# Vision tower block on one core: gate weights on GpSimd, norm statistics of two chunks at once, a fold by matmul, nine experts on VectorE, and a new order of work

## The chip, the cores and the metric

One core of a Trainium2 chip runs the whole program. The metric is the device time of one execution in microseconds (us); less is better.

## What is computed

Four images of 56x56 pixels with 64 channels go through one transformer layer. The reference, cut down:

```python
def tower(x, cls_tok, ...):
    h = window_attention(x)             # 4x4 windows, shifted by 2, 8 heads of 8, softmax, output projection
    h = concat([cls_tok, h])            # 3137 tokens per image
    h = h + retention(layernorm(h))     # rotary Q and K, (Q K^T * decay) V
    h = h + moe(layernorm(h))
    return h

def moe(x):                             # 16 experts, 64 -> 128 -> 64
    logits = x @ gate_w + gate_b
    vals, ids = top_k(logits, 2)
    weight = softmax(vals)
    y = x + sum_k weight_k * (relu(x @ w1[id_k] + b1[id_k]) @ w2[id_k] + b2[id_k])
    return (y - mean(y)) / sqrt(var(y) + 1e-5) * gamma + beta
```

All 16 experts are computed for all tokens, and each expert's hidden values are multiplied by a gate row that is zero where the expert was not chosen.

## The kernel before

The 12,544 image tokens are cut into 28 blocks of 448 (8 image rows). A block is 4 chunks of 112 tokens; block 0 is the class token alone, one chunk. Each engine has one long queue, and all engines are kept apart by semaphores that are written out by hand. The loop `run` goes over slots; a slot has 128 steps. The tables `PE_AT`, `ACT_AT`, `DVE_AT`, `POOL_AT` and `SP_AT` give each piece of a block a number: number divided by 128 says how many slots after the block's first the piece stands, the remainder says where within the slot. So in each slot every engine works on about six blocks at once, each in another phase, in the order of the remainders. The numbers set only the order on an engine; what an engine really waits for are semaphores.

A block passes through these phases:

- window attention: `w_project_qk`, `w_project_v` on TensorE; copies to SBUF by ScalarE; `w_expand_k` moves K by 8 small transfers into head order; `w_store_v` writes V to HBM and `w_spread_v` reads it back by 8 small transfers into `v_heads`, behind the semaphore `v_stored`; `w_scores`, softmax (VectorE reductions, GpSimd subtraction and product, ScalarE exponential), `w_turn_probs`, `w_values`, `w_project_out`
- first norm: `norm_stats` on VectorE (four `bn_stats`, four `bn_aggr`), `inverse_root` on GpSimd, `norm_apply` (`r_norm1`) on ScalarE, then `r_turn_xn` on TensorE
- retention: `r_project_qk`, `r_rotate`, `r_scores`, `r_state`, `r_output_near`, `r_output_far`
- second norm and gate: `r_gate`, `r_top` and `r_ids` on VectorE, `r_diff` on GpSimd, `r_gate_exp` on ScalarE, `r_weights` on GpSimd (with a power of -1), `r_gates` on VectorE, `r_turn_gates`; `r_store_gates` writes the gates to HBM and `r_spread_gates` reads them back, broadcast to 128 partitions, in four groups of four experts (`gate_rows`, 896 KB a group in SBUF)
- experts: `e_up` writes one of two PSUM banks in turn; an even expert is taken by VectorE in one instruction (bias, maximum, times gate row), an odd one by ScalarE (relu) and then GpSimd (times gate row). `e_down` takes two experts at a time. `e_up` of expert e waits until expert e-2 has been taken out of its bank
- the end of a block: `e_total` copies the PSUM sum, whose upper and lower 64 rows are two halves of the result; `e_fold` transposes it on TensorE into 128 columns a chunk, and `e_residual` on VectorE adds the two halves and the residual in two instructions; third norm, `e_finish`, `store`

The `free(...)` calls make TensorE wait until a PSUM bank that several phases share has been read. fp32 matmuls take two MATMUL records each in the trace; transposes and matmuls on the rounded fp32r parts take one.

Of the kernel before, what the change touches and what calls it, by code (L numbers as in the profile page):

```python
# [8 lines left out]
F32R = mybir.dt.float32r  # L9
# [15 lines left out]
CT = 2 * SIDE  # L25
# [19 lines left out]
ACT_AT = dict(x=6, k=31, q=23, v=71, exp=142, probs=157, values=166, out=190, norm1=204, xn=231, move_k=275,  # L45
              kt=288, rv=286, norm2=365, x2=397, exp_gate=412, gates=450, relu=(529, 537, 546, 551, 576, 587,
              589, 635), total=655, norm3=686)
DVE_AT = dict(v=58, rv=284, softmax=61, normalise=92, stats1=174, xn=191, rotate=197, mask=253, state=289,
              residual=309, stats2=316, x2=333, top=353, ids=414, gates=426, gated=(479, 497, 541, 548, 557,
              569, 574, 580), added=615, stats3=634)  # L50
POOL_AT = dict(x=0, shift=100, normalise=142, root1=181, rotate=260, root2=348, base=468, diff=403, weights=413,
               gated=(536, 537, 553, 554, 589, 619, 620, 638), root3=678, finish=683)
# [6 lines left out]
RELU_EVERY = 2  # L59
RELU_EXPERTS = EXPERTS // RELU_EVERY  # L60
DVE_EXPERTS = EXPERTS - RELU_EXPERTS

# [30 lines left out]
def relu_expert(e):  # L93

    return e % RELU_EVERY == RELU_EVERY - 1


def build_tower(nc, I, y, v_hbm, gates_hbm):
    ctx = ExitStack()
    with ctx:  # L100
# [11 lines left out]
        for group, parts in PACKED.items():  # L112
# [39 lines left out]
        ln_beta = views["beta"]  # L152
        half_power = sb("half_power", [CT, CHUNKS])
        minus_one = sb("minus_one", [CT, CHUNKS])
# [24 lines left out]
        stats, mean_var, var_eps, mean_neg, rstd, shift = (  # L179
            [sb(f"{name}{k}", shape) for k in range(3)]  # L180
            for name, shape in (("stats", [CT, CHUNKS, 6]), ("mean_var", [CT, CHUNKS, 2]), ("var_eps", [CT, CHUNKS]),
                                ("mean_neg", [CT, CHUNKS]), ("rstd", [CT, CHUNKS]), ("shift", [CT, CHUNKS])))
# [21 lines left out]
        top_w = sb("top_w", [CT, 2, CHUNKS])  # L204
        one_hot = sb("one_hot", [CT, 2, CHUNKS, EXPERTS])
        gates_a = sb("gates_a", [CT, 2, CHUNKS, EXPERTS])
# [52 lines left out]
        stats_done, var_ready, pool_chain, shift_ready = (  # L259
            [sem(f"{name}{k}") for k in range(3)]  # L260
            for name in ("stats_done", "var_ready", "pool_chain", "shift_ready"))
# [29 lines left out]
        chain_weights = sem("chain_weights")  # L291
# [3 lines left out]
        weights_ready = sem("weights_ready")  # L295
# [13 lines left out]
        chain_added = sem("chain_added")  # L309
# [32 lines left out]
        def taken(n, e):  # L342


            if relu_expert(e):
                return relu_done, RELU_EXPERTS * n + e // RELU_EVERY + 1
            return gated_dve, DVE_EXPERTS * n + e - e // RELU_EVERY + 1

        def gated(n, e):


            if relu_expert(e):
                return gated_pool, RELU_EXPERTS * n + e // RELU_EVERY + 1
            return taken(n, e)
# [14 lines left out]
        SETUP_WINDOW, SETUP_RETENTION, SETUP_EXPERTS, SETUP_BIAS = 8, 14, 17 + DVE_EXPERTS, 20 + DVE_EXPERTS  # L369
# [10 lines left out]
        def _(sp):  # L380
# [52 lines left out]
            def r_spread_gates(n, g):  # L433
                if n:
                    sp.wait_ge(gated_dve, DVE_EXPERTS * (n - 1) + (g + 1) * (GROUP - GROUP // RELU_EVERY))
                    sp.wait_ge(gated_pool, RELU_EXPERTS * (n - 1) + (g + 1) * GROUP // RELU_EVERY)
# [36 lines left out]
        def _(pe):  # L473
# [3 lines left out]
            def w_project_qk(n):  # L477
# [4 lines left out]
                free(pe, n, ((rot_ready,), 2, 0, 1), ((gates_split_ready,), 4, 0, 1), ((k_copied,), 1, 1, 2))  # L482
# [5 lines left out]
            def w_project_v(n):  # L488
                pe.wait_ge(x_ready, n)
                if n == 1:  # L490
                    pe.wait_ge(setup, SETUP_WINDOW)
                free(pe, n, ((h1_ready,), 1, 1, 1),
                     ((k_dec_ready,), 2, 0, 1),
                     ((top_ready,), 3, 0, 1),
                     ((rot_ready,), 2, 0, 1),
                     ((v_copied,), 1, 1, 1))
# [6 lines left out]
            def w_scores(n):  # L503
# [3 lines left out]
                free(pe, n, ((att_t_ready,), 1, 1, 2),  # L507
                     ((probs_t_ready,), 1, 1, 1),
                     ((x2_split_ready,), 3, 0, 1),
                     ((max_ready,), 1, 1, 1))  # L510
# [8 lines left out]
            def w_turn_probs(n):  # L519
                pe.wait_ge(probs_ready, n)  # L520
                free(pe, n, ((x2_split_ready,), 2, 0, 1),
                     ((max_ready,), 0, 1, 1),
                     ((att_t_ready,), 1, 1, 2),
                     ((probs_t_ready,), 1, 1, 1))
# [959 lines left out]
```

## Time and the profile before

| | |
|---|---|
| median of 3 runs | 856.0 us (850.01, 856.0, 860.01) |
| the profiled execution | 861.68 us |
| its span, first to last instruction | 859.9 us |
| around the span | 1.8 us |
| mean granted TensorE clock | 0.955 of full speed |
| busy: TensorE, VectorE, ScalarE, GpSimd | 791.4, 572.6, 516.0, 620.5 us |

The profiled execution is 5.7 us above the median. Matmuls overlap, so TensorE's busy time counts a pipeline's tail as well, and the distance between two starts says more than a duration. "Idle before" in brackets is the time in which the engine had nothing under way, and what ended it; "issue" stands for a release that the profile does not show.

### The profile page before, as it was taken

The page shows a single profiled execution, that of the slowest core. Times are in us where ns is not written, and L with a number is a line of the kernel's source. Part 1 is how long each engine was busy: PE and PEld are TensorE (multiplying, and loading weights), DVE is VectorE, ACT ScalarE, POOL GpSimd, SP SyncE. Part 2 cuts the span into 40 slices and gives each one's busy share as a digit, 9 for nine tenths or more (in the row PEclk, how much of TensorE's full clock was granted, in tenths as well). Part 3 has the DMA queues.
Part 4 walks back from the last instruction along what each step waited for, and adds up shares of the span by engine and source line. Part 5 has one row for each costly group of instructions (what it writes and reads, how often), then busy time and mean ns, then how long its engine had stood idle before and what let it go on. Part 6 is the DMA issues. An engine that isn't in the chain of part 4 may idle for free.

```text
span 859.9 us, 21071 instructions
## 1 busy us (share of the span) xinstructions
PE 791.4 (92%) x6723; PEld 569.9 (66%) x6723; DVE 572.6 (67%) x2023; ACT 516.0 (60%) x1141; POOL 620.5 (72%) x914
## 2 busy tenths in 40 slices
PE   1698999999999999999999998999999999999884
PEld 1587877667776677766777666666776667776442
DVE  3434477774787777867777675677777777787641
ACT  2325366764676676766666665666767667665342
POOL 3324478776888877888778885778788787887574
PEclk9975699998999999999999998999999999999998
DMA  2514455655456555565545644565445665455440
GB/s 68 130 30 93 150 175 142 207 157 179 121 183 202 160 161 142 161 202 160 175 132 156 203 157 108 151 182 179 154 125 185 171 190 160 120 169 179 178 179 11
DMA packets 153133, 130.82 MB, mean 152 GB/s; under 512 B 126657, under 2 KB 137409, under 8 KB 152897
## 3 DMA queue, kind: packets, MB, share of 16 engines
q1 hardware_dynamic: 153024, 129.49, 50.1%
q8 instruction: 55, 0.90, 0.4%
q14 instruction: 54, 0.43, 0.1%
HBM read 118.97 MB, written 7.26 MB: 147 GB/s over the span
## 4 chain that ended last, share of the span: by engine, by line
PE 77%; ACT 8%; issue 4%; POOL 2%; DVE 2%; ACTq 0%; POOLq 0%; DVEq 0%
PE up L731 21%; PE down L738 16%; PE bank L547 6%; ACT xn L867 5%; PE bank L568 3%; PE bank L625 3%; PE bank L515 3%; PE bank L594 3%; PE bank L666 3%; PE bank L560 3%; PE bank L656 3%; ACT hidden L940 2%; PE bank L640 2%; PE bank L698 2%; PE bank L689 2%
## 5 line engine op out<-in xcount | busy, mean ns | idle before, releaser
L1355 POOL TENSOR_TENSOR hidden<-hidden,gate_rows 128x448 f32<-128x448 f32 (+1 forms) x232 | 258.1, 1123 | 68.2 <-ACT hidden L940 67.7
L1218 DVE SCALAR_TENSOR_TENSOR hidden<-up,up_bias_neg,gate_rows 128x448 f32<-128x448 f32 (+1 forms) x232 | 154.7, 667 | 72.2 <-PE up L731 70.9
L731 PE MATMUL up<-x_split,up_wh 128*128 128x448 f32 (+1 forms) x464 | 195.3, 421 | 5.2 <-DVE hidden L1218 3.5
L940 ACT ACTIVATE hidden<-up,packed_experts 128x448 f32<-128x448 f32 (+1 forms) x232 | 143.7, 619 | 80.3 <-PE up L731 79.0
L738 PE MATMUL down<-hidden,packed_experts 128*64 128x448 f32 (+1 forms) x928 | 190.8, 543 | 0.4 <-POOL hidden L1355 0.4
L731 PE MATMUL up<-x_split,up_wl 128*128 128x448 f32 (+1 forms) x464 | 172.8, 372 | 0.0
L731 PEld LDWEIGHTS up<-x_split,up_wh 128*128 128x128 f32 x464 | 90.4, 195 | 57.7 <-issue 41.5
L738 PEld LDWEIGHTS down<-hidden,packed_experts 128*64 128x64 f32 x928 | 59.2, 138 | 86.5 <-issue 81.8
L1318 POOL TENSOR_TENSOR mean_neg<-mean_var,minus_one 112x4 f32<-112x4 f32 (+1 forms) x87 | 17.6, 202 | 108.3 <-DVE mean_var L1087 108.2
L731 PEld LDWEIGHTS up<-x_split,up_wl 128*128 128x128 f32 x464 | 91.0, 196 | 3.6
L1320 POOL TENSOR_TENSOR rstd<-var_eps,half_power 112x4 f32<-112x4 f32 (+1 forms) x87 | 88.0, 1012 | 6.8
L547 PEld LDWEIGHTS bank<-probs_t,v_heads 128*64 128x64 f32 x1568 | 54.7, 153 | 17.4 <-issue 16.7
L547 PE MATMUL bank<-probs_t,v_heads 128*64 128x16 f32 x1568 | 57.2, 219 | 8.7 <-issue 8.3
L932 ACT ACTIVATE gates_split<-bank 32x448 fp32r<-32x448 f32 (+1 forms) x29 | 15.2, 524 | 70.8 <-PE down L738 70.8
L1056 DVE TENSOR_TENSOR v_tok<-bank,v_tok 112x256 f32<-112x256 f32 x28 | 11.9, 424 | 65.7 <-ACT v_tok L831 65.7
L851 ACT ACTIVATE att_t<-bank,packed_window 64x224 f32<-64x224 f32 x56 | 24.9, 444 | 39.1 <-PE bank L547 38.4
L867 ACT ACTIVATE xn<-h,shift,rstd 112x128 f32<-112x128 f32 x113 | 46.3, 479 | 2.4 <-POOL shift L1321 2.3
L946 ACT ACTIVATE total<-down 128x448 f32<-128x448 f32 (+1 forms) x29 | 15.5, 534 | 53.5 <-PE down L738 53.5
L867 ACT ACTIVATE x<-h,shift,rstd 112x128 f32<-112x128 f32 x113 | 46.6, 483 | 1.3 <-POOL shift L1321 1.1
L1141 DVE SCALAR_TENSOR_TENSOR state<-state,bank 64x64 f32<-64x64 f32 x108 | 22.9, 212 | 36.1 <-PE bank L640 33.2
L867 ACT ACTIVATE normed<-res,shift,rstd 112x64 f32<-112x64 f32 x113 | 40.3, 428 | 6.7 <-POOL shift L1321 6.7
L515 PE MATMUL bank<-k_heads,q_zero 128*32 128x128 f32 x896 | 33.4, 295 | 9.9 <-DMA k_heads<-k_sb 7.6
(143 smaller groups left out, 1612.2 us busy)
## 6 DMA issues: line engine op xcount, KB each, us to landing
gate_rows<-gates_hbm SPq DMA_DIRECT2D x112, 896.0 KB, 5.4
x_in<-in_x SPq DMA_DIRECT2D x56, 112.0 KB, 2.7
k_heads<-k_sb SPq DMA_DIRECT2D x224, 14.0 KB, 2.3
v_heads<-v_hbm SPq DMA_DIRECT2D x224, 14.0 KB, 2.6
v_hbm<-v_tok SPq DMA_DIRECT2D x28, 112.0 KB, 6.2
rotary<-in_rotary SPq DMA_DIRECT2D x7, 448.0 KB, 3.9
out_y<-h SPq DMA_DIRECT2D x28, 112.0 KB, 2.1
packed_experts<-in_experts SPq DMA_DIRECT2D x1, 1640.0 KB, 9.1
```

The costliest lines, as they stand in the source:

```text
L515: last = mm(out[32 * c:32 * c + 32, g * 128:(g + 1) * 128], q_zero[:, p].rearrange("p w q -> p (w q)"), k_heads[:, :, p], start=True, stop ...
L547: last = mm(out, v_heads[:, k, 2 * odd + wr].rearrange("p h d -> p (h d)"), probs_t[:, col:col + QUERIES], start=True, stop=True)
L560: last = mm(out[0:CT, c * EMB:(c + 1) * EMB], att_t[:, c * CT:(c + 1) * CT], out_w[:], start=True, stop=True)
L568: last = pe.transpose(out[:, c * CT:(c + 1) * CT], src[:, c].rearrange("p a n -> p (a n)"), ident[0:CT, 0:CT])
L594: last = mm(out[:, 0:width(n)], r_w[s][:, 2 * k:2 * k + 2].rearrange("p a b -> p (a b)"), xn_split[:, 0:width(n)], start=(s == 0), stop=(s ...
L731: last = mm(up_ps[e % 2][:, 0:width(n)], up_w[s][:, e], x2_split[n % 2][:, 0:width(n)], start=(s == 0), stop=(s == 1))
L738: last = mm(down_ps[64 * half:64 * half + 64, 0:width(n)], down_w[:, e], hidden[:, (EXPERTS * n + e) % HIDDEN_BUFS, 0:width(n)], start=Fal ...
L867: last = A(out[:, c], broadcast(src[:, c], 1, 2) if twice else src[:, c], ACT.Identity, bias=shift[k][:, c:c + 1], scale=rstd[k][:, c:c + 1])
L940: A(hidden[:, (EXPERTS * n + e) % HIDDEN_BUFS, 0:width(n)], up_ps[e % 2][:, 0:width(n)], ACT.Relu, bias=up_bias[:, e:e + 1]).then_inc(relu ...
L1218: dve.scalar_tensor_tensor(hidden[:, (EXPERTS * n + e) % HIDDEN_BUFS, 0:w], up_ps[e % 2][:, 0:w], up_bias_neg[:, e:e + 1], gate_rows[:, e, ...
L1320: ch(TT(rstd[k][:, 0:C], var_eps[k][:, 0:C], half_power[:, 0:C], ALU.pow))
L1355: TT(middle, middle, gate_rows[:, e, 0:w], ALU.mult).then_inc(gated_pool, 1)
```

## The change

1. `r_gates` moves to GpSimd. `r_weights` with its power of -1 goes. VectorE takes a reciprocal of the denominator (`r_inverse`), and GpSimd builds gates = (one_hot0 + one_hot1 * exp) * inverse, rounded part and rest, in five instructions.
2. `norm_stats`: one `bn_stats` reads two chunks interleaved, so that its even and odd statistics are those of one chunk each. `bn_aggr` goes, and with it one wait of VectorE; GpSimd scales mean and sum of squares by one product over 8 numbers in place of one over 4, and waits for it.
3. `e_fold` becomes a matmul with a 128x64 matrix of two stacked identities, which adds the two halves; `e_residual` is one instruction.
4. VectorE takes nine experts (0, 2, 4, 6, 7, 9, 11, 13, 15), ScalarE with GpSimd seven (1, 3, 5, 8, 10, 12, 14).
5. The order on every engine is new, and so is which phase uses which of the five shared PSUM banks. The other matmuls are the same.

```diff
-PE_AT = dict(qk=30, v=84, scores=96, probs=175, values=(179, 180), out=198, xn=243, rqk=263, rv=296,
-             rscores=304, state=309, near=325, far=334, x2=400, gate=411, turned=465, open=578, up=(529, 540,
-             553, 558, 561, 562, 566, 576, 583, 584, 597, 600, 619, 626, 645, 646), down=(614, 615, 616, 635,
-             638, 658, 665, 666), fold=677)
+PE_AT = dict(qk=41, v=87, scores=119, probs=155, values=(174, 180), out=212, xn=252, rqk=274, rv=282,
+             rscores=322, state=352, near=376, far=379, x2=406, gate=427, turned=483, open=554, up=(529, 535,
+             549, 552, 556, 557, 590, 593, 604, 614, 626, 633, 634, 637, 639, 652), down=(562, 605, 648, 650,
+             651, 659, 660, 661), fold=676)
+ACT_AT = dict(x=0, k=19, q=31, v=53, exp=126, probs=141, values=166, out=176, norm1=201, xn=233, move_k=276,
+              kt=302, rv=267, norm2=385, x2=388, exp_gate=417, gates=444, relu=(522, 530, 536, 568, 583, 594,
+              604), total=642, norm3=685)
+DVE_AT = dict(v=43, rv=255, softmax=73, normalise=100, stats1=151, xn=226, rotate=235, mask=278, state=305,
+              residual=343, stats2=344, x2=365, top=381, ids=384, inverse=396, gated=(492, 494, 510, 525, 533,
+              567, 598, 606, 615), added=629, stats3=630)
+POOL_AT = dict(x=9, shift=110, normalise=138, root1=179, rotate=271, root2=379, base=478, diff=402,
+               denominator=413, gates=422, gated=(528, 549, 582, 607, 615, 632, 648), root3=657, finish=681)
-SP_AT = dict(x=45, k=37, v_out=69, v=95, gates_out=425, gates=(433, 436, 459, 516), store=682)
-BANK = dict(qk=4, v=3, scores=0, probs=0, values=0, out=3, xn=2, rq=3, rk=4, rv=1, state=1, ret=2, x2=0, gate=3,
-            turned=4, fold=2, kt=3, rscores=2)
+SP_AT = dict(x=51, k=5, v_out=77, v=113, gates_out=424, gates=(436, 491, 513, 542), store=677)
+BANK = dict(qk=0, v=0, scores=1, probs=2, values=3, out=3, xn=1, rq=0, rk=3, rv=4, state=4, ret=3, x2=1, gate=1,
+            turned=2, fold=3, kt=1, rscores=2)
...
+RELU = (1, 3, 5, 8, 10, 12, 14)
+GATED = tuple(e for e in range(EXPERTS) if e not in RELU)
...
             def e_fold(n):
...
-                    last = pe.transpose(out[0:CT, c * 128:(c + 1) * 128], total[:, c * CT:(c + 1) * CT], ident[:])
+                    last = mm(out[0:CT, c * EMB:(c + 1) * EMB], total[:, c * CT:(c + 1) * CT], fold_w[:], start=True, stop=True)
...
             def norm_stats(src, k, n):
-                for c in range(chunks(n)):
-                    ins = dve.bn_stats(stats[k][:, c], src[:, c])
-                ins.then_inc(stats_done[k], 1)
-                dve.wait_ge(stats_done[k], n + 1)
                 if n:
                     dve.wait_ge(shift_ready[k], n)
-                for c in range(chunks(n)):
-                    ins = dve.bn_aggr(mean_var[k][:, c], stats[k][:, c])
-                ins.then_inc(var_ready[k], 1)
+                    pairs = [src[:, c:c + 2].rearrange("p c d -> p d c") for c in range(0, CHUNKS, 2)]
+                else:
+                    pairs = [broadcast(src[:, 0], 2, 2)]
+                for i, pair in enumerate(pairs):
+                    ins = dve.bn_stats(stats[k][:, 2 * i:2 * i + 2].rearrange("p c s -> p (c s)"), pair)
+                ins.then_inc(stats_ready[k], 1)
...
+            def r_gates(n):                      # on GpSimd
+                ch = link(pool, chain_gates, n, 3)
+                pool.wait_ge(one_hot_ready, n + 1)
+                pool.wait_ge(top_inv_ready, n + 1)
...
+                inverse = broadcast(top_inv[:, 0:C], 2, EXPERTS)
+                ch(TT(gates_mix[:, 0:C], one_hot[:, 1, 0:C], broadcast(top_exp[:, 0:C], 2, EXPERTS), ALU.mult))
+                ch(TT(gates_mix[:, 0:C], one_hot[:, 0, 0:C], gates_mix[:, 0:C], ALU.add))
+                TT(gates[:, 0:C, 0].bitcast(F32R), gates_mix[:, 0:C], inverse, ALU.mult)
+                ch(TT(gates[:, 0:C, 4], gates_mix[:, 0:C], inverse, ALU.mult))
+                TT(gates[:, 0:C, 1].bitcast(F32R), gates[:, 0:C, 4], gates[:, 0:C, 0], ALU.subtract).then_inc(gates_ready, 1)
```

## Rows read from the trace of the kernel before

**Rows 1.** The page, busy time by engine: us, share of the span, instructions.
```profile
PE 791.4 (92%) x6723; PEld 569.9 (66%) x6723; DVE 572.6 (67%) x2023; ACT 516.0 (60%) x1141; POOL 620.5 (72%) x914
```

**Rows 2.** The chain that ended last, around the end of one period: start, us, what.
```profile
449.63 1.55 ACT xn L867 x4
```

**Rows 3.** TensorE in order of time: start us, us, line, out<-in, count [idle before].
```profile
125.64 0.60 PE L568 MATMUL bank<-packed_window,xn 112*128 112x112 f32 x4 [0.44 <-ACT xn L867]
...
437.06 0.37 PE L731 MATMUL up<-x_split,up_wh 128*128 128x448 f32 x1
437.26 0.37 PE L731 MATMUL up<-x_split,up_wl 128*128 128x448 f32 x1
437.56 1.81 PE L547 MATMUL bank<-probs_t,v_heads 128*64 128x16 f32 x56
...
450.42 0.37 PE L731 MATMUL up<-x_split,up_wl 128*128 128x448 f32 x1
451.23 0.60 PE L568 MATMUL bank<-packed_window,xn 112*128 112x112 f32 x4 [0.44 <-ACT xn L867]
...
520.21 3.18 PE L547 MATMUL bank<-probs_t,v_heads 128*64 128x16 f32 x56 [1.98 <-issue]
...
754.16 0.60 PE L568 MATMUL bank<-packed_window,xn 112*128 112x112 f32 x4 [0.44 <-ACT xn L867]
```

**Rows 4.** Busy time in three stretches, each one period; PEclk is the granted clock.
```profile
478.58:505.20 26.62, 26.18 (x236) 18.77 (x237) 19.93 (x71) 18.12 (x41) 21.59 (x32) 1.00 0.55 164
505.20:536.50 31.30, 28.89 (x236) 21.26 (x237) 18.73 (x71) 18.14 (x41) 21.57 (x32) 0.89 0.46 136
...
179.84:211.32 31.48, 29.31 (x236) 21.63 (x236) 18.88 (x72) 18.17 (x41) 21.59 (x32) 0.89 0.53 161
```

**Rows 5.** SyncE's queue in order of time.
```profile
421.21 2.22 SPq L439 DMA_DIRECT2D gate_rows<-gates_hbm  x2
423.48 0.42 SPq L411 DMA_DIRECT2D v_hbm<-v_tok  x1
...
429.90 5.25 SPq L422 DMA_DIRECT2D v_heads<-v_hbm  x8
```

**Rows 6.** DMA issues, whole run: count, KB each, median us to landing.
```profile
gate_rows<-gates_hbm SPq DMA_DIRECT2D x112, 896.0 KB, 5.4
...
v_heads<-v_hbm SPq DMA_DIRECT2D x224, 14.0 KB, 2.6
v_hbm<-v_tok SPq DMA_DIRECT2D x28, 112.0 KB, 6.2
```

**Rows 7.** Groups by line, whole run: count, busy us, mean ns, idle before.
```profile
L1355 POOL TENSOR_TENSOR hidden<-hidden,gate_rows 128x448 f32<-128x448 f32 (+1 forms) x232 | 258.1, 1123 | 68.2 <-ACT hidden L940 67.7 <-issue 0.2
L1218 DVE SCALAR_TENSOR_TENSOR hidden<-up,up_bias_neg,gate_rows 128x448 f32<-128x448 f32 (+1 forms) x232 | 154.7, 667 | 72.2 <-PE up L731 70.9
...
L1087 DVE BATCH_NORM_AGGREGATE mean_var<-stats 112x2 f32<-112x6 f32 x339 | 32.4, 157 | 3.0
...
L1338 POOL TENSOR_TENSOR top_w<-top_den,minus_one 112x4 f32<-112x4 f32 (+1 forms) x29 | 29.1, 1004 | 2.3
L656 PE MATMUL bank<-v,att 112*112 112x64 f32 x226 | 28.4, 272 | 0.0
L1204 DVE TENSOR_TENSOR gates<-gates_a 112x64 f32<-112x64 f32 (+1 forms) x29 | 26.8, 924 | 1.0
L1364 POOL TENSOR_TENSOR h<-normed,packed_experts 112x256 f32<-112x256 f32 (+1 forms) x29 | 21.0, 723 | 6.0 <-ACT normed L867 5.9
L1068 DVE TENSOR_REDUCE row_max<-logits 128x32 f32<-128x512 f32 x28 | 19.2, 686 | 1.0
L1321 POOL TENSOR_TENSOR shift<-mean_neg,rstd 112x4 f32<-112x4 f32 (+1 forms) x87 | 17.6, 202 | 6.8
...
L752 PE MATMUL bank<-packed_window,total 128*112 128x128 f32 x113 | 17.2, 273 | 0.7 <-ACT total L946 0.6
...
L1081 DVE BATCH_NORM_STATS2 stats<-res 112x6 f32<-112x64 f32 x113 | 16.9, 211 | 0.0
```

More of the change, by code:

```diff
@@ L48 @@
[L48 to L52, printed above, removed]
-SP_AT = dict(x=45, k=37, v_out=69, v=95, gates_out=425, gates=(433, 436, 459, 516), store=682)
@@ L258, in build_tower @@
         h1_ready = sem("h1_ready")
-        stats_done, var_ready, pool_chain, shift_ready = (
-            [sem(f"{name}{k}") for k in range(3)]
-            for name in ("stats_done", "var_ready", "pool_chain", "shift_ready"))
+        stats_ready, pool_chain, shift_ready = (
+            [sem(f"{name}{k}") for k in range(3)] for name in ("stats_ready", "pool_chain", "shift_ready"))
         xn_ready = sem("xn_ready")
@@ L1214, in e_gated @@
                     dve.wait_ge(down_done, COUPLES * (n - 1) + (e - HIDDEN_BUFS + EXPERTS) // 2 + 1)
-                if e % GROUP == 0:
+                if e == next(x for x in GATED if x // GROUP == e // GROUP):
                     dve.wait_ge(gate_rows_in[e // GROUP], 16 * n + 16)
@@ L1221, in e_residual @@
             def e_residual(n):
-                ch = link(dve, chain_added, n, 1)
                 dve.wait_ge(moe_folded, n + 1)
@@ L1225, in e_residual @@
                     dve.wait_ge(normed3_ready, n)
-                out = bank[BANK["fold"]][0:CT, 0:chunks(n) * 128].rearrange("p (c s n) -> p c s n", s=2, n=EMB)
                 C = chunks(n)
-                ch(TT(res[:, 0:C], out[:, :, 0], x2[n % 4][:, 0:C, 0], ALU.add))
-                TT(res[:, 0:C], out[:, :, 1], res[:, 0:C], ALU.add).then_inc(moe_added, 1)
+                TT(res[:, 0:C], bank[BANK["fold"]][0:CT, 0:C * EMB].rearrange("p (c n) -> p c n", n=EMB), x2[n % 4][:, 0:C, 0],
+                   ALU.add).then_inc(moe_added, 1)
             def e_norm3_stats(n):
@@ L1253, in slot @@
                     for n in at(DVE_AT["ids"]): r_ids(n)
-                    for n in at(DVE_AT["gates"]): r_gates(n)
+                    for n in at(DVE_AT["inverse"]): r_inverse(n)
                     for i in range(DVE_EXPERTS):
-                        for n in at(DVE_AT["gated"][i]): e_gated(n, i + i // (RELU_EVERY - 1))
+                        for n in at(DVE_AT["gated"][i]): e_gated(n, GATED[i])
                     for n in at(DVE_AT["added"]): e_residual(n)
@@ L1309, in inverse_root @@
             def inverse_root(n, k, applied):
-                ch = link(pool, pool_chain[k], n, 2)
-                pool.wait_ge(var_ready[k], n + 1)
+                ch = link(pool, pool_chain[k], n, 3)
+                pool.wait_ge(stats_ready[k], n + 1)
                 if n == 0:
@@ L1380, in slot @@
                     for n in at(POOL_AT["diff"]): r_diff(n)
-                    for n in at(POOL_AT["weights"]): r_weights(n)
+                    for n in at(POOL_AT["denominator"]): r_denominator(n)
+                    for n in at(POOL_AT["gates"]): r_gates(n)
                     for k in range(RELU_EXPERTS):
-                        for n in at(POOL_AT["gated"][k]): e_gated(n, RELU_EVERY * k + RELU_EVERY - 1)
+                        for n in at(POOL_AT["gated"][k]): e_gated(n, RELU[k])
                     for n in at(POOL_AT["root3"]): inverse_root(n, 2, normed3_ready)
```

171 lines of the change are left out of this document (80 added, 91 removed).

## The prediction

> **What bounds the kernel now.** I read the busy times first: TensorE is busy for 92% of the span, GpSimd for 72%, VectorE for 67% [rows 1]. A share is an average, so next comes the length of a period. Take the same matmul of each block, the first of `r_turn_xn`, in TensorE's order of time: it starts at 125.64 us and 23 periods later at 754.16 [rows 3], so 628.52 us or 27.33 us a period. An undisturbed period takes 26.62, a disturbed one up to 31.48 [rows 4]. So 23 x 26.62 = 612.3 are plain work and 16.2 us are disturbance; what is left of the span, some 231 us, is filling and draining.
>
> In a plain period TensorE has one gap. The last wide matmul starts at 450.42, and the next work at 451.23, 0.81 us later, where two wide matmuls back to back are 0.20 apart (437.06 to 437.26) [rows 3]. So 0.61 us of 26.62 are lost, each period, and the bracket names ScalarE's `r_norm1`. The chain of waits agrees: it leaves TensorE there for ScalarE, whose four norm instructions start at 449.63 and take 1.55 us [rows 2]. Everything else in the period is TensorE at work.
>
> The disturbances have one place: `w_values`. At 520.21 it starts after 1.98 us without a named release [rows 3]; it needs `v_heads`, which comes by transfer. In SyncE's queue V is written at 423.48, behind two gate-row transfers issued at 421.21; the eight reads follow at 429.90 and take 5.25 us to issue [rows 5], and each lands 2.6 us later [rows 6]: 429.90 + 5.25 + 2.6 = 437.75, while TensorE gets to `w_values` at 437.56 [rows 3]. The slack is nothing, so any late landing stops TensorE. Two of these stops are followed by a stretch at a lower granted clock (mean 0.89 of full over the period [rows 4], full being 2.4 GHz): 31.30 - 26.62 = 4.68 us lost for a stop of 1.98. So TensorE's amount of work, its 0.61 us gap and the late V are what a change can move; freeing VectorE or GpSimd counts only through these.
>
> **Fold by matmul.** Four transposes a block go; the row has 17.2 us for 113, so 0.61 us a block. Four fp32 matmuls of 64 columns on 112-column weights come; the nearest row is `r_output_near`, 28.4 us for 226 records, so 8 x 0.126 = 1.01 us a block [rows 7]. TensorE works 0.40 us a block longer (bounds 0 and 0.45, from the same row at other neighbours). This stands on the path. For it VectorE saves one of two instructions, which is off the path except at the very end.
>
> A rule of the Trainium skill speaks against this edit, too. The rows show two records and 0.25 us for an fp32 matmul of 64 columns against 0.15 for a transpose of 128 [rows 7]. FP8 and Floating Point Precision, section TensorE Precision Notes, says that a true fp32 product takes four passes through the array. By that alone an estimate is 4 x 64 against 128 column times, at 2.4 GHz 0.05 us more a chunk or 0.21 a block instead of 0.40; the total would be 5 us lower. The rows agree in direction.
>
> **New order on TensorE.** Wide work next to narrow work costs extra: from the last wide matmul to `w_values` it is 0.30 us (437.26 to 437.56), against 0.20 between wide ones [rows 3]. The old order has nine wide runs of up-projections and three runs of down-projections. The new one has nine and four, `down` 0 splits the two halves of `w_values`, and the narrow pieces have other neighbours. I count about three more such joints at 0.1 us: +0.3 us a period (bounds 0 and 0.5).
>
> **The gap.** Laid end to end by the new table, TensorE has 8.1 us between the start of `w_project_out` and `r_turn_xn`. In that time ScalarE must copy h1 (0.4), VectorE take statistics, GpSimd do the root (two products of 0.2, a sum of 0.2, the power of 1.0) and ScalarE norm (1.55 [rows 2]), behind `r_evac_gates` and two relus. In the old order ScalarE's copy of the gates waited there for the first down-projection; now `down` 0 stands 12 us earlier. Adding durations I get the norm done 1.1 us before TensorE wants it. So the 0.61 us go. Next late is VectorE (a rival, below). Per period: 26.62 - 0.61 + 0.40 + 0.30 = 26.71, over 24 periods +2 us. TensorE's order gives and takes about the same.
>
> **V's way through memory.** In the new SyncE order V is written behind one gate-row transfer instead of two, and `w_values` comes 14.8 us after the write instead of 14.1 (423.48 to 437.56 [rows 3, 5]). A gate-row transfer is 896 KB and lands in 5.4 us, V's write in 6.2 [rows 6], mostly the queue ahead of it; with one ahead I take 4.5 to 5 (bounds 3 and 6.2). The reads then start some 1.3 us earlier, with 0.7 us more room: 2 us of slack where there was none. The stop of 1.98 would just fit. Bounds of what is won: 0 and 16.2. I take 13, all but some 3. The next in line are K's transfers, with about 2 us.
>
> **GpSimd.** It gives up one expert product (1.12 us a block) and the power with its neighbours (1.0 + 0.2), and gets five products over 64 numbers. Between 0.20 us for 4 numbers and 0.72 for 256, a straight line gives 0.32 for 64 [rows 7], so 1.6 us and three short waits: 1.9 (bounds 1.0 and 3.6). The third link in each of three roots adds 0.25. Sum: about -0.2 us a block of 21.6 busy [rows 4]; it isn't the bound.
>
> **VectorE.** Gates leave: the sum over 64 numbers alone takes 0.92 us [rows 7]; with its neighbours some 2.1 us a block. The three aggregations a block go (32.4 us over the run, 1.1 us a block). The statistics are half as many instructions on twice the numbers: four took 16.9 / 29 = 0.58 us; I take 0.43 (bounds 0.29 and 0.9, the strided read being unseen). One more expert costs 0.67, a reciprocal 0.2. Sum about -3 us a block. None of it is on the path in a plain period; hidden by TensorE it is worth nothing there.
>
> That sum of 64 numbers takes 0.92 us where the product over 256 numbers on GpSimd takes 0.72 [rows 7] and VectorE's own much larger reduction over 512 takes 0.69: VectorE was held up, beside GpSimd's products. SBUF — State Buffer, section SBUF: two separate sides, says that VectorE with two SBUF inputs and a GpSimd instruction take turns on one pair of ports, whole instructions at a time. By it the moved gates cost GpSimd no more than the line above, and would cost up to 0.7 us each if they met VectorE's instructions of that kind, of which few stay.
>
> **Ends of the run.** Draining, the last block's way is serial: one residual instruction (0.4) and aggregation (0.4) less, 0.1 for the fold more, so -1 us with the gates' shorter way. Filling, K of the next block is projected after `w_turn_probs` instead of before, which I price at +1 us (bounds -2 and +4).
>
> **Sum**, against the profiled execution: 861.7 + 2 (periods) - 13 (V in time) - 1 + 1 (ends) = 850.7. The median of the runs shown is 5.7 us lower, 856.0; that execution had more disturbance than the middle one, so about 10 us of disturbance are in the median. Without any, the old order would take 861.7 - 16.2 = 845.5; the new one 845.5 + 2 + some 1 to 3 left = 848.5 to 850.5. I forecast 849.0 us, 0.8% below the median. A measurement of this kernel can hardly tell less than 1% from no change: the three runs lie 1.2% apart.
>
> **Rivals.**
> (a) The joints cost nothing and the fold hides: the period falls to 26.62 - 0.61 + 0.1 = 26.1, 24 x 0.5 = 12 us, and V is in time: 845.5 - 12 = 834 to 842, say 840. For it speaks that fold and gate row are narrow already; against it the measured 0.40. Chance 0.22.
> (b) VectorE becomes late, slower than before. After `w_scores` VectorE does two softmax instructions (0.69 each [rows 7]) and expert 11 (0.67), 2.05 us and 0.2 of latency, before `up` 13 may write its bank. TensorE has `near`, `up` 11 and 12, `far` and `xn` in between, 3.0 us: slack 0.75 us. If VectorE comes to the softmax over 0.75 us late (state chain and expert 9 stand right ahead, and relus on ScalarE wait in the same way), each further us costs a us a period. From 0.35 us of stop it eats the gain; at 0.8 us the time is 849 + 24 x 0.8 = 868. Chance 0.13.
> (c) V's way is no shorter: the write lands 6 us after its issue as before, TensorE keeps its stops: 856 + 2 = 858. For it: landing times vary with all traffic, which the change doesn't lower. Chance 0.17.
> (d) The forecast, 845 to 855, has 0.48.
>
> The range reaches from 838, in (a), to 862, above (c), and leaves out most of (b) and the low end of (a). Faster by over 1% means under 847.4: (a) and a quarter of (d), 0.37. Slower by over 1%, over 864.6: most of (b), 0.10. Between: 0.53.
>
> **What would show it.** A plain period of 26.6 to 26.8 us and no wait on `r_norm1` before `r_turn_xn`; `w_values` without "issue" stops; the fold group at 28 us for 226 records; GpSimd's gates at 0.3 us an instruction; no period at a low clock. Wrong would be: waits of `up` on VectorE's hidden in every period, or a new wait at `w_scores` for K or at `w_turn_gates` for GpSimd; or a period at 26.1.

## The result and the profile after

| | before | after |
|---|---|---|
| median (lowest to highest) | 857.75 us (850.01 to 860.01, 4 runs) | 821.92 us (820.67 to 822.78, 4 runs) |
| the profiled execution / its span | 861.68 / 859.9 us | 821.99 / 820.2 us |
| mean granted TensorE clock | 0.955 | 0.970 |

The ratio is 0.960 (95% interval 0.953 to 0.966): 36 us faster. Ratios and intervals here and below are taken over the fast runs alone, those within 1.5% of a kernel's fastest, so they can differ from the quotient of two medians. The forecast was 849.0 with a range of 838 to 862, so the time lies below the range. "Faster by over 1%" had been given 0.37, second to "between" with 0.53, and the size was missed.

The page of after: busy times, the clock in 40 slices, the chain by engine, two groups by line and four groups of DMA issues. They answer to [rows 1, 2, 6, 7].

```profile
PE 776.6 (95%) x6836; PEld 571.8 (70%) x6836; DVE 491.7 (60%) x1431; ACT 503.0 (61%) x1112; POOL 598.6 (73%) x973
...
PEclk9985599999999999999999999999999999999998
...
PE 92%; DVE 2%; POOL 2%; issue 2%; ACT 1%; SPq 1%; DMA 0%; POOLq 0%; DVEq 0%; ACTq 0%
...
L1358 POOL TENSOR_TENSOR hidden<-hidden,gate_rows 128x448 f32<-128x448 f32 (+1 forms) x203 | 225.7, 1119 | 50.9 <-ACT hidden L937 50.7
L1211 DVE SCALAR_TENSOR_TENSOR hidden<-up,up_bias_neg,gate_rows 128x448 f32<-128x448 f32 (+1 forms) x261 | 172.0, 668 | 114.1 <-PE up L727 113.7
...
gate_rows<-gates_hbm SPq DMA_DIRECT2D x112, 896.0 KB, 5.0
...
k_heads<-k_sb SPq DMA_DIRECT2D x224, 14.0 KB, 1.8
v_heads<-v_hbm SPq DMA_DIRECT2D x224, 14.0 KB, 2.4
v_hbm<-v_tok SPq DMA_DIRECT2D x28, 112.0 KB, 4.8
```

ScalarE has all but left the chain (1%): it is TensorE for 92%. The granted clock has no dent after the fill. TensorE in order of time says the same; no start between the fill and the drain has idle time before it. The first `r_turn_xn` behind the fill (called the first anchor below; the last, 23 periods later, is the last anchor), the one of the period measured below, and the last anchor, with the work in front of the middle one and one `w_values`, answer to [rows 3]:

```profile
118.94 0.60 PE L564 MATMUL bank<-packed_window,xn 112*128 112x112 f32 x4
...
419.81 0.99 PE L543 MATMUL bank<-probs_t,v_heads 128*64 128x16 f32 x28
...
457.46 0.36 PE L727 MATMUL up<-x_split,up_wl 128*128 128x448 f32 x1
457.75 0.99 PE L661 MATMUL bank<-state,qk_rot 64*112 64x64 f32 x8
458.68 0.60 PE L564 MATMUL bank<-packed_window,xn 112*128 112x112 f32 x4
...
720.01 0.60 PE L564 MATMUL bank<-packed_window,xn 112*128 112x112 f32 x4
```

Busy time in the last stretch of the fill, in one plain period and in the drain (columns as in [rows 4]: start and end, length, busy time of TensorE, its weight loads, VectorE, ScalarE and GpSimd, granted clock, share of the DMA engines, GB/s):

```profile
64.49:118.94 54.45, 52.92 (x438) 46.45 (x437) 28.40 (x92) 29.71 (x69) 29.44 (x58) 0.66 0.45 123
...
458.68:484.81 26.13, 26.13 (x241) 19.21 (x241) 16.88 (x49) 17.67 (x39) 20.80 (x34) 1.00 0.59 170
720.01:820.20 100.19, 86.91 (x535) 53.52 (x534) 49.76 (x138) 44.61 (x95) 66.48 (x104) 0.97 0.44 155
```

From the first to the last anchor are 720.01 - 118.94 = 601.07 us, and 23 x 26.13 = 601.0: no disturbance at all. The same stretch took 628.52 before. So the 39.7 us between the spans are:

| where | before | after | difference |
|---|---|---|---|
| disturbance in 23 periods | 16.3 | 0.0 | -16.3 |
| 23 plain periods | 26.62 each | 26.13 each | -11.2 |
| ahead of the first anchor | 125.64 | 118.94 | -6.7 |
| behind the last anchor | 105.74 | 100.19 | -5.5 |

SyncE's queue of after, which answers to [rows 5], and by line the paired statistics and two of the five instructions of the new gates:

```profile
402.52 0.31 SPq L432 DMA_DIRECT2D gates_hbm<-gates_t  x1
402.88 1.76 SPq L385 DMA_DIRECT2D x_in<-in_x  x2
405.56 0.35 SPq L440 DMA_DIRECT2D gate_rows<-gates_hbm  x1
405.95 0.43 SPq L412 DMA_DIRECT2D v_hbm<-v_tok  x1
406.49 0.36 SPq L440 DMA_DIRECT2D gate_rows<-gates_hbm  x1
410.45 5.25 SPq L423 DMA_DIRECT2D v_heads<-v_hbm  x8
```

```profile
L1085 DVE BATCH_NORM_STATS2 stats<-h 112x6 f32<-112x128 f32 x114 | 28.1, 288 | 5.8 <-ACT h L857 4.7
L1342 POOL TENSOR_TENSOR gates<-gates 112x64 fp32r<-112x64 f32 (+1 forms) x29 | 9.2, 319 | 2.3
L1338 POOL TENSOR_TENSOR gates_mix<-one_hot,top_exp 112x64 f32<-112x64 f32 (+1 forms) x29 | 8.3, 287 | 1.1 <-DVE one_hot L1192 0.7 <-DVE top_inv L1199 0.3
```

V is in `v_heads` at 410.45 + 5.25 + 2.4 = 418.10, and `w_values` starts at 419.81: 1.7 us of slack where there was none.

### The profile page after: what moved, and what is told of

It reads as the page before. It is cut to its first block, busy times and chain, and to the rows that moved or that the text cites. A ratio compares the mean times of both kernels' runs of the same rounds, so it can differ in the third digit from the quotient of the medians.

```text
span 820.2 us, 20760 instructions
## 1 busy us (share of the span) xinstructions
PE 776.6 (95%) x6836; PEld 571.8 (70%) x6836; DVE 491.7 (60%) x1431; ACT 503.0 (61%) x1112; POOL 598.6 (73%) x973
## 4 chain that ended last, share of the span: by engine, by line
PE 92%; DVE 2%; POOL 2%; issue 2%; ACT 1%; SPq 1%; DMA 0%; POOLq 0%; DVEq 0%; ACTq 0%
PE up L727 25%; PE down L734 22%; PE bank L543 6%; PE bank L513 4%; PE bank L564 4%; PE bank L661 3%; PE bank L651 3%; PE bank L619 3%; PE bank L591 3%; PE bank L556 3%; PE bank L749 3%; PE bank L694 2%; PE bank L634 2%; PE bank L522 2%; PE bank L486 2%
## 5 line engine op out<-in xcount | busy, mean ns | idle before, releaser
L1358 POOL TENSOR_TENSOR hidden<-hidden,gate_rows 128x448 f32<-128x448 f32 (+1 forms) x203 | 225.7, 1119 | 50.9 <-ACT hidden L937 50.7
L1211 DVE SCALAR_TENSOR_TENSOR hidden<-up,up_bias_neg,gate_rows 128x448 f32<-128x448 f32 (+1 forms) x261 | 172.0, 668 | 114.1 <-PE up L727 113.7
L734 PE MATMUL down<-hidden,packed_experts 128*64 128x448 f32 (+1 forms) x928 | 196.6, 545 | 0.0
L937 ACT ACTIVATE hidden<-up,packed_experts 128x448 f32<-128x448 f32 (+1 forms) x203 | 126.1, 621 | 99.3 <-PE up L727 96.7
L727 PE MATMUL up<-x_split,up_wl 128*128 128x448 f32 (+1 forms) x464 | 169.9, 366 | 0.0
L1310 POOL TENSOR_TENSOR moments<-stats,moment_scale 112x8 f32<-112x8 f32 (+1 forms) x87 | 17.8, 205 | 78.9 <-DVE stats L1085 77.3
L1163 DVE TENSOR_TENSOR x_split<-bank,x_split 64x448 fp32r<-64x448 f32 (+1 forms) x29 | 17.9, 616 | 46.7 <-ACT x_split L911 46.7
L1285 POOL TENSOR_TENSOR shifted<-logits,row_max 128x512 f32<-128x512 f32 x28 | 30.7, 1095 | 18.1 <-DVE row_max L1066 18.1
L1064 DVE TENSOR_TENSOR logits<-bank,packed_window 128x512 f32<-128x512 f32 x28 | 19.4, 692 | 31.4 <-PE bank L513 31.4
L924 ACT ACTIVATE gates_t<-bank 16x448 f32<-16x448 f32 (+1 forms) x29 | 15.3, 528 | 36.4 <-PE bank L694 36.4
```

Of the source, the lines that this page charges most:

```text
L727: last = mm(up_ps[e % 2][:, 0:width(n)], up_w[s][:, e], x2_split[n % 2][:, 0:width(n)], start=(s == 0), stop=(s == 1))
L734: last = mm(down_ps[64 * half:64 * half + 64, 0:width(n)], down_w[:, e], hidden[:, (EXPERTS * n + e) % HIDDEN_BUFS, 0:width(n)], start=Fal ...
L937: A(hidden[:, (EXPERTS * n + e) % HIDDEN_BUFS, 0:width(n)], up_ps[e % 2][:, 0:width(n)], ACT.Relu, bias=up_bias[:, e:e + 1]).then_inc(relu ...
L1211: dve.scalar_tensor_tensor(hidden[:, (EXPERTS * n + e) % HIDDEN_BUFS, 0:w], up_ps[e % 2][:, 0:w], up_bias_neg[:, e:e + 1], gate_rows[:, e, ...
L1285: TT(shifted[:], logits[:], broadcast(row_max[:], 3, QUERIES), ALU.subtract).then_inc(shifted_ready, 1)
L1358: TT(middle, middle, gate_rows[:, e, 0:w], ALU.mult).then_inc(gated_pool, 1)
```

## Experiments

Theory A, from the comparison of the traces: what gained is the order of two queues, V's place among the gate-row transfers on SyncE and `down` 0 ahead of the norm on TensorE; the lighter VectorE and GpSimd are hidden. Theory B: the relief of the engines (gates on GpSimd, paired statistics, nine experts on VectorE) is what gained. The kernel before differs by chip (medians of 855 to 868 us on four chips), the changed one hardly (820 and 822 on two), so kernels are compared on one chip where there is such a pair.

**Two moves in the kernel before.** `b_gates1_late` moves one gate-row transfer behind V's write:

```diff
-SP_AT = dict(..., gates=(433, 436, 459, 516), store=682)
+SP_AT = dict(..., gates=(433, 455, 459, 516), store=682)
```

> The kernel before, with one move in SyncE's queue: the second gate-row transfer goes behind V's write. Theory A (the order of the transfers and of TensorE's queue made the gain): V's write lands about 1.4 us earlier, the stops before w_values go, and with them the half-clock stretches behind them: 16 us less than the profiled execution of before, 843 to 847 us, plain periods still 26.62 us with the 0.6 us gap before r_turn_xn. Theory B (the relief of VectorE and GpSimd made it): no change, 850 to 860 us with the same stops.

`b_down0_early` moves the first down-projection ahead in TensorE's order:

```diff
-down=(614, 615, 616, 635, 638, 658, 665, 666)
+down=(602, 615, 616, 635, 638, 658, 665, 666)
```

> The kernel before, with one move in TensorE's queue: the first down-projection goes ahead of w_scores. Theory A: ScalarE's copy of the gates is released about 1 us earlier and the gap of 0.6 us before r_turn_xn goes, a plain period is 26.0 to 26.1 us and the run 12 to 14 us shorter, 842 to 846 us, unless V, which has no slack, then stops TensorE more often. Theory B: the norm chain through VectorE and GpSimd is late by itself, the gap stays within 0.2 us of 0.6.

`b_both` does both.

> Both moves in the kernel before. Theory A: 828 to 834 us, plain periods of 26.0 to 26.1 us without stops, so that two moves in two queues give most of the change's 36 us and the rest lies in filling and draining. Theory B: 850 us or more.

Measured on one chip, beside 854.72 of the kernel before: 847.74 (0.993, 0.988 to 0.997), 851.70 (0.987, 0.975 to 0.998) and 837.02 (0.980, 0.971 to 0.989). The first keeps the period of 26.62 and its gap; V's write lands in 3.8 us instead of 6.2, and three stops are left. The second has a period of 26.11 without a gap, so 0.51 us are won; but TensorE comes to V sooner, stops there in 14 periods, and V's write takes 7.1 us to land. This is read from an execution of 854.68 us, the slowest of its four (839.97 to 854.68). Two rows of it, one of the 14 starts of `w_values` (the view ends at 440, in the middle of its 56 matmuls) and the landing:

```profile
438.45 1.79 PE L547 MATMUL bank<-probs_t,v_heads 128*64 128x16 f32 x30 [1.25 <-issue]
```

```profile
v_hbm<-v_tok SPq DMA_DIRECT2D x28, 112.0 KB, 7.1
```

With both, the first anchor is at 123.14 and the 24th at 728.60: 605.46 us, 4.9 more than 23 plain periods of 26.11, in eight stops of 0.19 to 0.62 us. Half of the whole gain, 17.7 us of 36 (the interval allows 10 to 25), thus comes with two numbers in the old order and no new instruction. Whether the moves are worth more together than apart, the times don't tell: the medians of each alone are 7.0 and 3.0 us lower, but the ratios (0.7% and 1.3%) add up to the 2.0% of both. The traces speak for it: with the gap closed and V late the 23 periods hold 22.4 us of disturbance (from 123.23 to 746.12 are 622.89 us, less 23 x 26.11), with V early 4.9, as closing the gap takes away the slack that V needs.

**Relief in the old order.** `b_gates_norm` is the kernel before with points 1 and 2 of the change; `b_fold_mm` is the kernel before with point 3.

```diff
-gates=426      (VectorE)        weights=413               (GpSimd)
+inverse=415    (VectorE)        denominator=413, gates=420 (GpSimd)
```

> The kernel before, in its old order and with its old fold and expert split, but with the gates on GpSimd and the norm statistics in pairs without aggregation. Theory A: the plain period stays 26.62 us with its gap, the stops for V stay, only the drain loses its wait of 2.8 us for the gates and 1 us of the tail: 2 to 6 us below before. Theory B: the norm is ready earlier, the gap goes, 12 us and more below before.

> The kernel before with the fold by matmul alone. By the undone fold in the changed kernel (25.76 against 26.13 us a period) it costs 0.36 us a block on TensorE: the plain period 26.98 us, the run 9 to 11 us above before, 864 to 867 us, if the stops for V stay as they are; if the longer period gives V room, only 0 to 5 us above.

`b_gates_norm`: 859.43 us beside 866.86, ratio 0.996 (0.988 to 1.004), no difference. The period is 26.55, the gap on `r_norm1` stays, and the stops at `w_values` stay. In the drain the wait for gates, 2.84 us before, is down to 0.21; 3.85 us behind it stands another one of the old length:

```profile
817.69 0.47 PE L731 MATMUL up<-x_split,up_wh 128*128 128x448 f32 x1 [2.85 <-ACT hidden L940]
```

So theory B fails as it stands, by the period and the stops; the interval of the times alone would still allow 10 us. `b_fold_mm`: 869.00 us, ratio 1.002 (0.993 to 1.011), period 26.97, so the matmuls cost 0.35 us each period; this execution had seven stops, and the sum of both is within its scatter.

**One part of the change undone in the new order.** V's place first: `a_gates1_early` puts the second gate-row transfer back ahead of V's write.

```diff
-SP_AT = dict(..., gates=(436, 491, 513, 542), store=677)
+SP_AT = dict(..., gates=(436, 437, 513, 542), store=677)
```

> The changed kernel with the second gate-row transfer ahead of V's write again, as before the change. In its trace the eight reads of V end 1.7 us before w_values needs them. Theory A: V's write lands 1 to 1.5 us later, the slack falls to 0.2 to 0.7 us, and late landings stop TensorE again in some periods: 822 to 830 us, the spread of the runs over 3 us. Theory B: stops stay away, 821 to 823 us.

845.05 us (843.67 to 846.72), 0.977 of the kernel before (0.971 to 0.983): this one transfer costs 23 us against the changed kernel on another chip, and more than was expected. V's write lands in 6.3 us. The plain period is still 26.13, but 16 periods show a stop at `w_values`, and one of 1.51 us is followed by a stretch at a lower clock. By the anchors (124.88 and 744.06) 18 us are lost in the 23 periods and 6 ahead of them, where a stop of 2.54 us stands. The row of TensorE and that period's busy time:

```profile
513.00 1.30 PE L543 MATMUL bank<-probs_t,v_heads 128*64 128x16 f32 x28 [1.51 <-issue]
```

```profile
498.01:531.98 33.97, 32.45 (x241) 24.04 (x241) 17.18 (x49) 17.64 (x39) 21.71 (x35) 0.80 0.44 131
```

That period is 7.8 us longer than a plain one, with a stop of 1.5.

`a_gates_vector` takes the gates back to VectorE, with the power on GpSimd.

> The changed kernel with the gates made on VectorE again and the weights with the power of -1 on GpSimd again; all else, the order too, is as after. Theory A (order on TensorE and of the transfers): the plain period stays 26.13 us, since TensorE hides it; the drain gets 1 to 4 us longer: 822 to 826 us. Theory B (relief): waits of TensorE in every period, the run over 830 us.

831.84 us (828.81 to 836.07), about 10 us slower than the changed kernel. The time alone is what theory B said, but there is no wait in the periods: they take 26.11 us, unchanged. All of it is in the drain, 111.44 us from the last anchor instead of 100.19, at a clock of 0.91 instead of 0.97. Two long waits for gates stand there; the longest one for gates in the changed kernel is 0.38:

```profile
765.79 0.58 PE L694 MATMUL bank<-packed_window,gates 112*80 112x112 f32 x4 [2.98 <-DVE gates L1204]
...
791.42 0.97 PE L694 MATMUL bank<-packed_window,gates 112*80 112x112 f32 x4 [2.89 <-DVE gates L1204]
```

```profile
719.46:830.90 111.44, 91.77 (x535) 56.49 (x534) 57.90 (x147) 44.68 (x95) 66.04 (x95) 0.91 0.41 140
```

`a_norm_old` takes the statistics back, four `bn_stats` and four `bn_aggr`. `a_again` is the changed kernel on the same chip.

> The changed kernel with the old norm statistics (one bn_stats a chunk, then bn_aggr). Theory A: the plain period stays 26.13 us, since the norm is ready over 0.5 us before TensorE asks for it; filling and draining get 1 to 3 us longer: 822 to 825 us. Theory B (relief of VectorE made the period): TensorE waits before r_turn_xn in each period, 830 us and more.

> The changed kernel once more, unchanged, beside the next three on one chip. 820 to 823 us; a chip on which the kernel before takes 10 us more should leave it where it is, if late transfers are what differs between chips.

826.99 us (824.45 to 828.30) against 820.12 (817.86 to 822.39): the ranges don't meet, and the medians are 7 us apart. The period is 26.18 against 26.13, which is 1 us in all; the drain is 103.05 against 100.19; the first anchor is at 120.27 against 114.84, but the fill scatters by 4 us in the changed kernel itself (118.94 and 114.84). Against the first execution of the changed kernel, whose fill is like its own, the span is 825.6 - 820.2 = 5.4 us longer, and 2 of the 2.9 us in the drain are a lower clock (0.95 against 0.97). What the paired statistics are worth lies between 3 and 7 us.

`a_split8` and `a_split8_b` go back to eight experts on either side, with two placements of the product that GpSimd gains.

```diff
-RELU = (1, 3, 5, 8, 10, 12, 14)
+RELU = (1, 3, 5, 7, 9, 11, 13, 15)
```

> The changed kernel with the old split of experts, eight for VectorE (even) and eight for ScalarE and GpSimd (odd), each put where the new order has room. Theory A: TensorE hides the split, the period stays 26.1 us and the drain changes by less than 4 us: 819 to 826 us. Theory B: GpSimd, again with 1.1 us more a block and the gates besides, is late for down-projections in every period: 835 us and more.

> As the run with eight experts each (851.8 us, period 27.1), but VectorE takes expert 14 before the two instructions of the softmax sum and the xn remainder instead of behind them; in that run's trace up-projection 0 waited for it, 0.32 us and more a period. If only the place was bad: period 26.1 to 26.2 us and 820 to 826 us, so the nine-to-seven split itself is worth little. If eight products on GpSimd beside the gates are too many: period 26.6 us and more, over 832 us.

851.76 us (0.990, 0.985 to 0.994) and 848.08 (0.993, 0.986 to 1.001). Both have a period of 27.11 to 27.12, 1.0 us longer. In the first TensorE waits for VectorE in each period, 0.32 us before an up-projection and 0.2 before a down-projection. In the second these waits are gone, and one row returns in every period:

```profile
449.09 0.97 PE L734 MATMUL down<-hidden,packed_experts 128*64 128x448 f32 x4 [0.77 <-POOL hidden L1358]
```

So in this order neither of the two placements hides an eighth product on GpSimd. It isn't GpSimd's load, 21.7 us of 27.1 in this period: the product that TensorE waits for runs from 447.81 to 448.95, at the end of ten us of GpSimd's instructions without a break. Whether some other placement hides it stays open.

`a_fold_transpose` takes the old fold back, transposes and two VectorE instructions; `a_fold_again` repeats it on another chip.

```diff
-last = mm(out[0:CT, c * EMB:(c + 1) * EMB], total[:, c * CT:(c + 1) * CT], fold_w[:], start=True, stop=True)
+last = pe.transpose(out[0:CT, c * 128:(c + 1) * 128], total[:, c * CT:(c + 1) * CT], ident[:])
```

> The changed kernel with the fold undone: four transposes and two instructions of VectorE again. If the fold by matmul costs TensorE its 0.36 us a block on the path, the period is 25.75 to 25.8 us and the run 811 to 813 us. If it paid for itself through VectorE, 822 us or more.

> The changed kernel with the fold by transposes once more. As in its first run: 812 to 816 us, period 25.76 us, whatever the kernel before takes on this chip.

814.18 us (813.28 to 816.73) and 816.63 (815.71 to 818.06), both outside the 820.67 to 822.78 of the changed kernel, though on other chips. The period falls from 26.13 to 25.76. The matmul fold is the part of the change that costs time: 23 x 0.37 = 8.5 us by the period, 5 to 8 by the medians of two other chips.

`a_q_first` lets ScalarE copy Q before K, as the old order did.

```diff
-ACT_AT = dict(x=0, k=19, q=31, ...
+ACT_AT = dict(x=0, k=31, q=19, ...
```

> The changed kernel with ScalarE copying Q before K, as the kernel before did; the waits of the shared PSUM bank go to K's semaphore. If copying K first is what starts w_scores 2 us earlier at the start of the run (16.3 against 18.3 us), it comes back: scores at 17.5 to 18.5 us, the run 1 to 4 us longer, 822 to 826 us, and K's slack of 2 us in a period still holds. If filling is ruled by other things, no difference.

843.80 us (839.58 to 849.79), ratio 0.984 (0.970 to 0.998), 24 us above `a_again` on the same chip. The fill behaves as expected: `w_scores` first starts at 18.31, in `a_again` at 16.19, and the first anchor is at 118.08 instead of 114.84, at nearly the same granted clock (0.86 and 0.85). The rows are those of `a_again`, then of `a_q_first`:

```profile
16.19 1.94 PE L513 MATMUL bank<-k_heads,q_zero 128*32 128x128 f32 x32 [4.29 <-DMA k_heads<-k_sb]
```

```profile
18.31 1.94 PE L513 MATMUL bank<-k_heads,q_zero 128*32 128x128 f32 x32 [5.23 <-DMA k_heads<-k_sb]
```

The larger part was not expected. TensorE stops for V in 11 of the 23 periods, 0.16 to 1.19 us, which with what follows costs 8.8 us in all, and once more for 1.75 us at 742.76, behind the last anchor. The stretch from there to the next `r_turn_xn` takes 32.22 us where the changed kernel has 24.14, at a mean granted clock of 0.79:

```profile
727.96:760.18 32.22, 30.47 (x204) 22.52 (x203) 16.25 (x46) 14.63 (x33) 19.60 (x32) 0.79 0.42 129
```

V's write lands in 4.7 us, as in the changed kernel, but it is issued 0.8 us behind the anchor of that period (410.65 and 409.84) instead of 0.5 ahead of it (405.95 and 406.41). SyncE's queue of this kernel shows why:

```profile
397.88 4.96 SPq L407 DMA_DIRECT2D k_heads<-k_sb  x8
402.95 0.51 SPq L440 DMA_DIRECT2D gate_rows<-gates_hbm  x1
...
405.96 0.31 SPq L432 DMA_DIRECT2D gates_hbm<-gates_t  x1
...
410.26 0.35 SPq L440 DMA_DIRECT2D gate_rows<-gates_hbm  x1
410.65 0.43 SPq L412 DMA_DIRECT2D v_hbm<-v_tok  x1
```

K's moves are issued 1 us later in the period (12.0 us ahead of the next anchor instead of 13.0), and a gate-row transfer follows them, 3.0 us ahead of the write of the gates to HBM. The next gate-row transfer waits for that write to land: issued 405.96, landed by 410.26, 4.3 us, where the changed kernel needs 405.56 - 402.52 = 3.0. V's write stands behind that wait in the same queue.

**The best of both.** `a_fold_v_first` is the old fold in the new order, with V's write ahead of both gate-row transfers.

```diff
-SP_AT = dict(x=51, k=5, v_out=77, ...
+SP_AT = dict(x=51, k=5, v_out=51, ...
```

> The fold by transposes, and V's write moved further ahead in SyncE's queue, in front of the first gate-row transfer too. If V has room already, as the trace says, nothing is left to win: 812 to 816 us. If late V still costs in places (one stop of 0.29 us was seen), up to 1 us less. If V's write then stands in front of gate rows that are wanted sooner, 1 to 5 us more.

812.72 us (809.14 to 813.37), 0.951 of the kernel before (0.946 to 0.956), beside 816.63 of `a_fold_again` on the same chip. V's write lands in 2.4 us, and no period is disturbed (two are in `a_fold_again`, 1.1 us in all; the fill is 1.0 us shorter and the drain 1.6, with the same waits but a clock of 0.96 instead of 0.95):

```profile
gate_rows<-gates_hbm SPq DMA_DIRECT2D x112, 896.0 KB, 5.3
...
v_heads<-v_hbm SPq DMA_DIRECT2D x224, 14.0 KB, 4.2
v_hbm<-v_tok SPq DMA_DIRECT2D x28, 112.0 KB, 2.4
```

```profile
450.00:475.76 25.76, 25.76 (x246) 18.86 (x240) 18.11 (x51) 17.63 (x40) 20.69 (x34) 1.00 0.58 175
```

The two landings trade 2.4 us for 1.8: the reads of V now meet the gate rows.

## Why the prediction was wrong

The gap, the fold and V's place were foreseen. What failed was the term for the joints, which had the wrong sign, and the term for the ends of the run, put at nothing; the stops were sized a little low.

**The gap: right.** 0.61 us were to go; `b_down0_early` shows 0.51 in the old order (0.60 off the up-projections and the gap, 0.15 back on the down-projections, 0.05 off `r_turn_xn`), and the wait on `r_norm1` is gone.

**The fold: right.** +0.40 was said; the new order shows 26.13 - 25.76 = 0.37 and the old one 0.35. The estimate of 0.21 by the four passes of FP8 and Floating Point Precision, section TensorE Precision Notes, in the Trainium skill falls short of these 0.35 to 0.37.

**"I count about three more such joints at 0.1 us: +0.3 us a period": this step failed.** The period measures 26.62 - 0.51 + 0.37 + x = 26.13, so x = -0.35: 0.65 a period, 15 us in 23, off. Added up from each start to the next through one plain period of both kernels, the up-projections with the gap behind the last fall from 8.29 to 7.71, `r_turn_xn` from 0.53 to 0.37, `r_project_v` and `r_gate` from 0.85 to 0.68, and the fold rises from 0.36 to 0.72; everything else together rises by 0.06. The 32 down-projections are part of that rest: 6.47 before, 6.40 after, but 6.62 in `b_down0_early`, where one of them moves alone and no PSUM bank changes. So one piece in another place can cost 0.15, and the new order, with one run of down-projections more, takes less for them than the old one. I had one example of a joint (0.30 against 0.20) and counted joints of the new order only, not those that the old order loses. No single joint of the new order was tested, and its banks differ too, so the 0.35 is measured as a sum, and what makes it up stays open.

**V in time: the right place, too small.** The write was to land in 4.5 to 5 us and does in 4.8; the slack was to be 2 us and is 1.7. Two errors cancel in that: from V's write to `w_values` are 13.9 us (405.95 to 419.81), not 14.8, but the reads are issued 4.5 us behind the write instead of 6.4, so 1.9 us earlier and not 1.3. I kept 3 us of stops, none are left: -16.3 instead of -13. What a lost slack costs I had too low as well: the new order without it (`a_gates1_early`) is 23 us slower.

**"-1 + 1 (ends)": this step failed too.** Measured: -6.7 ahead of the first anchor and -5.5 behind the last. I had priced the last block's chain alone, by durations of instructions, and had not listed TensorE's waits in the drain. Added up from its order of time they are 8.7 us before (2.84 of them for gates) and 4.7 after, so 4.0 of the 5.5. Taking the gates back makes the drain 11.3 us longer: there are two waits of nearly 3 us, and some 7 us are the lower clock, an estimate by length times one minus the mean granted clock (0.91 over 111.44 us against 0.97 over 100.19). Taking the statistics back makes it 2.9 us longer, 2 of them clock by the same estimate.

In the fill I had priced K's later projection and overlooked that ScalarE now copies K before Q. `a_q_first`, which takes that back, reaches the first anchor 3.2 us later than `a_again`. The rest of the 6.7 us is of the size of what the clock does from execution to execution. The fill, up to the first anchor, of the kernel before, the changed one, `b_gates1_late`, `a_again` and `a_q_first`:

```profile
0.00:125.64 125.64, 94.06 (x787) 79.82 (x787) 59.49 (x220) 51.70 (x122) 52.70 (x104) 0.80 0.37 101
```

```profile
0.00:118.94 118.94, 88.61 (x783) 76.33 (x783) 53.58 (x166) 51.92 (x120) 53.53 (x111) 0.81 0.39 103
```

```profile
0.00:120.15 120.15, 90.04 (x788) 75.84 (x788) 58.58 (x220) 51.91 (x122) 52.56 (x104) 0.83 0.39 105
```

```profile
0.00:114.84 114.84, 84.20 (x782) 72.09 (x782) 53.44 (x166) 51.80 (x120) 53.27 (x111) 0.85 0.41 107
```

```profile
0.00:118.08 118.08, 83.32 (x782) 71.49 (x782) 54.82 (x166) 52.08 (x120) 53.25 (x111) 0.86 0.39 103
```

By the estimate above the lower clock takes 25, 23, 20, 17 and 17 us of them. At full clock that leaves 101 and 100 us for the two in the old order, 96 and 98 for the two in the new one, and 102 for the new one with Q copied first.

**VectorE and GpSimd.** VectorE was to lose 3 us a block and loses 19.93 - 16.88 = 3.05. GpSimd was to lose 0.2 and loses 0.8; its sums over 64 numbers take 0.29 to 0.32 us, as the straight line said. "It isn't the bound" was right with seven products; with eight, TensorE waits 0.8 us each period for the place of one. In a period of either order the moved gates and the paired statistics are worth 0.07 us at most: taken back in the new one they make it 26.11 and 26.18 instead of 26.13, put into the old one 26.55 instead of 26.62.

**The rivals.** (a) had the right period, 26.1, for a wrong reason (the fold doesn't hide, the joints gain), and without the ends it gave 834 to 842. (b), VectorE late, and (c), V's way no shorter, didn't come. The chance of "faster by over 1%" was added up wrongly: (a) with 0.22 and a quarter of (d)'s 0.48 give 0.34, not 0.37.

**Sum of the errors:** joints about 15, ends 12, stops 3, against a gap counted 0.1 too high (-2): 28 of the 29 us between 850.7 and the profiled 822.0. Of the 12 at the ends some 3 to 5 are the granted clock.

## What to carry to other kernels

In a hand-ordered pipeline take the length of a plain period, the disturbance, the fill and the drain as four separate sums, and list every wait in the drain as carefully as those in the period. Before moving work between engines try moving single entries of the queues: here two numbers gave half of the gain, and a transfer issued one place too early costs 23 us. Look at the clock of the fill and the drain before explaining a difference there. And measure each part of a package alone in the new order, since one of its parts (the fold) was paid for by the others.

## What the runs showed of the hardware

- A small write behind large transfers in a queue took the longer the more of them were ahead: 112 KB of V landed in 2.4 us with no gate-row transfer of 896 KB right ahead, 3.8 to 5.0 with one, and 6.2 to 7.1 with two.
- A stop of 1.5 to 2 us can cost two to five times its length: 31.30 us for a period of 26.62 with a stop of 1.98 [rows 3, 4], and 33.97 for one of 26.13 with a stop of 1.51, at mean granted clocks of 0.89 and 0.80. It need not: in `a_gates1_early` the period with the stop of 1.42 us at 165.91 takes 27.61 us, 1.48 more than a plain one. Stops under 1 us cost little more than themselves in `b_both` (4.9 us over plain periods for eight stops that sum to 3.9).
- The same sum of 64 numbers on VectorE takes 924 ns on average in the kernel before [rows 7] and 252 in `a_gates_vector`. In the kernel before it mostly starts right behind the start of a GpSimd product, as at 308.26, and both end 0.1 us apart; in a block where no product runs beside it, at 200.31, it takes 0.22 us. The two rows of VectorE, then that of GpSimd:

```profile
308.26 1.16 DVE L1204 TENSOR_TENSOR gates<-gates_a 112x64 f32<-112x64 f32 x1
```

```profile
200.31 0.22 DVE L1204 TENSOR_TENSOR gates<-gates_a 112x64 f32<-112x64 f32 x1
```

```profile
308.21 1.13 POOL L1355 TENSOR_TENSOR hidden<-hidden,gate_rows 128x448 f32<-128x448 f32 x1 [0.29 <-ACT hidden L940]
```

```profile
L1202 DVE TENSOR_TENSOR gates<-gates_a 112x64 f32<-112x64 f32 (+1 forms) x29 | 7.3, 252 | 1.0
```

  The last row is that of `a_gates_vector`, where such a sum at 321.97 stands beside GpSimd's instructions of 0.2 us. The rows fit the lock on the shared ports in SBUF — State Buffer, section SBUF: two separate sides, of the Trainium skill. Nobody was late by it in a plain period: with these sums moved away, `b_gates_norm` has a period of 26.55 us instead of 26.62.
